# Gated cross-attention with a mixture of experts: the turned maxima copied by ScalarE, and the first tiles' entries loaded behind the last maxima

## The diff under test

ScalarE empties the bank of every "mt" unit, with a scaled copy into `mrow`; VectorE no longer does. The "max" products run over the 48 rows of a head that hold its queries and keys, not over 64, so there is no old row to add. At the start ScalarE makes the tanh ahead of the first such copy. On SyncE the job that loads the entries of tiles 0 to 7 moves behind the job of the last group's maxima (from planned slot 53.0 to 57.15), and on GpSimd the first four gathers move from slot 54.8 to 59.0, just ahead of the scatters of the third batch.

```diff
         def copied(unit):
-            return unit[0] in ("xt", "at", "xt2")
+            return unit[0] in ("xt", "at", "xt2", "mt")
...
-            jobs.append((rank_slot(1) + 8.2, 4, first_entries, B - 1, 0))
+            jobs.append((placed_slot(NG * B - 1) + 0.05, 4, first_entries, B - 1, 0))
             jobs.append((rank_slot(B - 2) + 4, 4, next_entries, B - 1, 0))
...
-            jobs.append((rank_slot(1) + 10, 4, first_gathers, NX))
+            jobs.append((rank_slot(B - 2) + 0.2, 4, first_gathers, NX))
...
             def copy_unit(u):
                 act.wait_ge(s_fill, number[u] + 1)
+                if u[0] == "mt":
+                    if u[1]:
+                        act.wait_ge(s_mrow[u[2]], 32 * u[1])
+                    nc.scalar.activation(mrow[:, u[2], :], WB[0:G, number[u] % NB, :], ACT.Copy,
+                                         scale=1.0 / MSCALE).then_inc(s_copied, 1)
+                    return
...
-            copy_units(first_units)
+            copy_units([u for u in first_units if u[0] == "xt"])
             act.wait_ge(s_small, 16 * 4)
             nc.scalar.activation(tg[:, :], gains[:, :], ACT.Tanh).then_inc(s_tanh, 1)
+            copy_units([u for u in first_units if u[0] != "xt"])
             first_deviation(TT, TILES)
...
-                elif kind == "mt":
-                    g = u[2]
-                    if b:
-                        dve.wait_ge(s_mrow[g], 32 * b)
-                    if b:
-                        last = nc.vector.scalar_tensor_tensor(out=mrow[:, g, :], in0=src[0:G, :],
-                                                              scalar=1.0 / MSCALE, in1=mrow[:, g, :],
-                                                              op0=ALU.mult, op1=ALU.add)
-                    else:
-                        last = nc.vector.tensor_scalar(mrow[:, g, :], src[0:G, :], 1.0 / MSCALE, None, ALU.mult)
...
-                    head = slice(64 * r, 64 * (r + 1))
+                    head = slice(64 * r, 64 * r + KS_ROWS)
                     last = nc.tensor.matmul(dst, QS[head, pair, P * tt:P * (tt + 1)],
                                             KS[head, pair, :], start=True, stop=True)
```

## The computation

```python
# x (4, 512, 256), ctx (4, 512, 256); 16 heads of 16; 8 experts, 2 for each token
q = einsum('btf,hfd->bhtd', layernorm(x), Wq) + bq          # keys and values likewise, of ctx
attn = softmax(einsum('bhtd,bhsd->bhts', q, k) / sqrt(16))   # over s
x = x + tanh(g_xattn) * ((attn @ v) @ Wo.T + bo)
h = layernorm(x)
weights = softmax(top_2(h @ gate))                           # scattered over the 8 experts
y = sum_n weights[n] * ((silu(h @ w0[n]) * (h @ w1[n])) @ wo[n])
x = x + tanh(g_ffn) * y
```

## Where the time went without the edit

| | before |
|---|---|
| median of 3 runs | 543.68 us (543.03 to 545.16) |
| profiled execution, own time | 544.08 us |
| its span | 542.3 us |
| TensorE busy | 460.4 us (85%) |
| VectorE busy | 390.5 us (72%) |
| ScalarE busy | 258.3 us (48%) |
| GpSimd busy | 225.8 us (42%) |
| mean granted TensorE clock | 0.944 of full speed |

### One profiled run, no edit

One profiled execution on the slowest core, in us unless ns is written; L12 is line 12 of the kernel. 1 busy time (PEld: TensorE's weight loads), 2 busy tenths in 40 slices (PEclk: granted clock), 3 DMA queues, 4 the chain that ended last, 5 costly groups with the idle time before them and its releaser, 6 DMA issues.

```text
span 542.3 us, 9106 instructions
## 1 busy us (share of the span) xinstructions
PE 460.4 (85%) x2730; PEld 217.2 (40%) x2730; DVE 390.5 (72%) x887; ACT 258.3 (48%) x323; POOL 225.8 (42%) x186
## 2 busy tenths in 40 slices
PE   3777998889988689978898497899979999999992
PEld 1411223222334122433123132566655666666661
DVE  8789787998778888798887654676864666555551
ACT  2203676985675784876577477232311222222220
POOL 6402252442322366232345206243554666755433
PEclk9955999999989899999689889999999999999997
DMA  8423114331344141234130211234244444444322
GB/s 270 127 80 87 50 42 128 116 107 40 92 109 146 54 107 41 61 116 129 24 102 2 72 47 8 24 82 95 20 41 41 61 62 77 63 66 70 50 30 30
DMA packets 33694, 40.23 MB, mean 74 GB/s; under 512 B 12625, under 2 KB 25745, under 8 KB 33649
## 3 DMA queue, kind: packets, MB, share of 16 engines
q0 software_dynamic: 12544, 24.95, 22.2%
q1 hardware_dynamic: 21104, 14.71, 10.7%
HBM read 23.25 MB, written 10.02 MB: 61 GB/s over the span
## 4 chain that ended last, share of the span: by engine, by line
PE 46%; DVE 24%; issue 10%; DMA 10%; POOL 4%; SPq 2%; ACT 2%; POOLq 1%; ACTq 0%
DVE mx L992 12%; PE PV L1228 7%; PE WB L1142 6%; DMA out<-E,filled 5%; PE WB L1157 4%; PE SC L1114 4%; PE SC L1115 3%; PE SC L1116 3%; PE SC L1214 2%; PE WB L1178 2%; DVE xn L776 2%; PE WB L1168 2%; DMA entry_by_slot<-entry,slot 2%; DVE nat L977 2%; PE WB L1280 2%
## 5 line engine op out<-in xcount | busy, mean ns | idle before, releaser
L992 DVE TENSOR_REDUCE mx<-WB 128x1 f32<-128x512 f32 x256 | 161.3, 682 | 26.8 <-PE WB L1157 25.9
L682 ACT ACTIVATE E<-SC 128x1024 f32<-128x1024 f32 x128 | 125.6, 1023 | 68.3 <-PE SC L1214 67.8
L511 POOL TENSOR_TENSOR WE<-stage,WE 128x1024 f16<-128x1024 f32 x24 | 51.0, 2124 | 138.7 <-ACT stage L654 138.7
L1157 PE MATMUL WB<-KS,QS 64*128 64x512 f16 x256 | 78.5, 424 | 27.9 <-DVE mx L992 21.0
L596 POOL DMA_INDIRECT out<-E,filled x39 | 61.8, 1584 | 71.0 <-ACT E L712 39.5
L1228 PE MATMUL PV<-E,V 128*17 128x512 f32 x512 | 72.5, 640 | 1.2 <-ACT E L682 0.8
L1062 DVE CAST nat<-WB 128x256 f16<-128x256 f32 x39 | 16.5, 424 | 69.8 <-PE WB L1259 68.0
L705 ACT ACTIVATE E<-SC 128x512 f32<-128x512 f32 x39 | 23.3, 597 | 89.6 <-PE SC L1116 89.6
L1214 PE MATMUL SC<-QS,KS 64*128 64x512 f16 x256 | 58.5, 401 | 8.4 <-DMA QS<-small 6.1
L1157 PEld LDWEIGHTS WB<-KS,QS 64*128 64x128 f16 x256 | 18.0, 95 | 118.3 <-DVE mx L992 76.2
L1114 PE MATMUL SC<-WE,nat 128*128 x156 | 59.3, 380 | 3.3 <-DVE nat L1064 1.7
(11 more groups left out here) (151 smaller groups left out, 719.9 us busy)
## 6 DMA issues: line engine op xcount, KB each, us to landing
stage<-in_w POOLq DMA_DIRECT2D x16, 512.0 KB, 4.2
stage<-in_wo POOLq DMA_DIRECT2D x8, 512.0 KB, 4.4
KS<-nat SPq DMA_DIRECT2D x96, 32.0 KB, 2.3
QS<-nat SPq DMA_DIRECT2D x96, 32.0 KB, 2.0
c<-in_ctxT POOLq DMA_DIRECT2D x4, 512.0 KB, 5.9
out<-X SPq DMA_DIRECT2D x4, 512.0 KB, 3.5
rows_by_token<-xn SPq DMA_DIRECT2D x4, 512.0 KB, 4.4
X<-in_x SPq DMA_DIRECT2D x1, 1536.0 KB, 10.9
```

Of the source, the lines that this page charges most:

```text
L511: nc.gpsimd.tensor_tensor(WE[:, e, 2 * m + 1, :], part_stage(n), WE[:, e, 2 * m, :], ALU.subtract).then_inc(s_wsplit, 1)
L682: nc.scalar.activation(E[:, n % 4, :, :], SC[:, n % 2, :, :], ACT.Exp, scale=SCORE_SCALE).then_inc(s_exp, 1)
L992: last = nc.vector.reduce_max(mx[:, g % 2, tt, (j % 2) * 2 + j // 2:(j % 2) * 2 + j // 2 + 1], src, AX_X)
L1157: last = nc.tensor.matmul(dst, QS[head, pair, P * tt:P * (tt + 1)], KS[head, pair, :], start=True, stop=True)
```

## Expected

Attention, with TensorE and VectorE both about 85% busy, then the expert tiles on TensorE set the end in turn. Sum: 543.7 - 5.8 (SyncE's queue) - 2.7 (copy) = 535.2 us, 8 in 10 between 531.0 and 539.5 us.

## Timing with the edit

Run time went down by 0.77%.

The changed kernel takes 540.24 us (median of 12 runs, 537.39 to 541.85) beside 544.35 us (12 runs, 541.84 to 546.0) for the kernel before: a ratio of 0.9923, with a 95% interval of 0.9907 to 0.994. That is 4.1 us faster. The forecast was 8.5 us, and 540.24 us lies above the range.

A forecast was written before the change was run, and what follows sets the result against it.

The forecast's parts named there:

- the order on SyncE's queue: Largest term: in the last batch, the maxima of group 2 wait behind eight entry loads, idling TensorE 6.06 us.
- The stall: TensorE's 6.06 us wait before the scores, group 2 of the last batch; removing it was counted as 5.8 us.
- the waits that return: At those scores, some of what the 6.06 us wait hid was to return, so the gain was 5.8 us.
- The copy: Second term, attention stage: moving VectorE's copy of the turned maxima to ScalarE was to gain 2.7 us net.
- the 11 us that VectorE copied: Copies of turned maxima, 0.67 to 0.68 us each over 16 groups; only part on the path, TensorE binding as often.
- a copy on ScalarE stands ahead of an exponential: Attention stage: copies cost about 0.6 us, ahead of exponentials waiting 58.2 us for scores; some free their bank later.
- the start, which the forecast held unchanged: Start of the kernel: claimed to be unchanged, with no gain or loss counted there.
- The product over 48 rows: Maxima product on TensorE: claimed to cost the same with 48 rows.
- The feared late tile 0: Start of the expert tiles: entries loaded late delay tile 0 by the 6 us just won; slower overall given 0.02.
- the loads of its entries: SyncE before tile 0: eight loads of 1.1 us, issued from about 312 us, end near 321 us, in time.
- ScalarE's copies stall TensorE by 1 us in each of 16 groups: Attention stage: ScalarE's late release of the bank stalls TensorE about 1 us per group; slower overall given 0.02.
- The 547 us: Whole kernel, strongest opposite case: late bank releases plus tile 0 delayed 6 us give about 547 us; slower given 0.02.

## Afterwards

### Why the prediction was wrong in size and right in direction

**The main cause of the measured gain is the order on SyncE's queue.** Before the change SyncE issued eight entry loads from 299.68 to 308.24 us, while the maxima of group 2 of the last batch, ready at 298.8 us, waited behind them; TensorE stood still for 6.06 us. With the entries and the first gathers moved alone, the kernel took 0.9904 (0.9884 to 0.9924) and, on another occasion, 0.9942 (0.9919 to 0.9966) of the time before, that is 5.2 and 3.1 us less (5.1 and 4.0 us by the medians); the whole change was 0.9923, 0.9933 and 0.9935. With the copy moved to ScalarE alone the ratio was 0.999 (0.9973 to 1.0008). This part of the forecast had its mechanism right.

**The stall was sized at 5.8 us and gave about 4.** The wait itself, 6.06 us, is gone, but the waits that return, which the forecast put at some 0.3 us, were about 2 us. The stretch from the transpose of the maxima of group 2 of the last batch to that of group 3 was 21.04 and 20.80 us in the two traces with the stall, and 16.94, 18.38, 16.35, 15.29, 16.83 and 16.83 us in six traces without it and without spare work: 20.92 less a mean of 16.77 makes 4.2 us. While TensorE stood still, VectorE had normalised the third batch. Without the stall TensorE waits for that work: 1.19 to 1.70 us for a maximum behind it and 0.73 us for the rows, in all six traces. TensorE's clock does not account for the shortfall, since it was as low with the stall: the mean granted clock from 295 to 315 us was 0.83 in both traces with it, and eight products right behind it took 1.81 and 1.91 us where at full clock they take 1.05. In five of the six traces without it the clock was 0.91, 0.83, 0.91, 0.91 and 0.91. In the sixth it was 1.00, and there the stretch was 15.29 us, 5.6 us less than with the stall. So a gain near the forecast came once, and then some 1.5 us of it from the clock: the same kernel with the same waits took 16.83 us in a trace where the clock fell.

**The copy was sized at 2.7 us and gave nothing that can be measured.** This is the step that failed most. It was a net figure: only part of the 11 us that VectorE copied lies on the path, and ScalarE's copies were let go almost free, since ScalarE waits for scores anyway. The copy moved alone measured 0.8 us between the medians, with an interval that includes zero. Beside the moved entries it lay on the other side, by 0.8 us (539.74 us against 538.96 us) and, on another occasion, by 2.3 us (539.91 us against 537.62 us, with intervals that overlap). By traces too: the transpose of the maxima of group 2 of the last batch, just before the stall, starts at 296.18, 295.11 and 294.63 us where VectorE copies, and at 295.11, 295.15, 295.44, 297.07 and 295.94 us where ScalarE does.

**The reason, by two pairs of runs: VectorE's relief is worth something, and ScalarE's copies take it back.** With ScalarE's copies kept and VectorE given a wait and a spare operation of 0.68 us at each of the 16 banks of transposed maxima, the kernel took 542.89 us where the changed kernel took 539.74 us on the same chip. The two intervals, 0.9973 to 1.0033 and 0.991 to 0.996, do not overlap. So the relief is worth 3.2 us by the medians and 3.7 us by the ratios, more than the 2.7 us that were to remain after ScalarE's price. A second pair gives that price: the kernel with VectorE loaded by the spare operation and ScalarE copying took 542.89 us, the one with VectorE copying and ScalarE free took 538.96 us, and 3.9 us lie between them, 3.3 us by the ratios. These two intervals, 0.9973 to 1.0033 and 0.9919 to 0.9966, do not overlap either. Gain and price are of one size, and the forecast counted hardly anything for the price. It argued that a copy on ScalarE stands ahead of an exponential that waits for scores anyway, 58.2 us in that stage; ScalarE's idle time was no measure of what its copies cost. The spare operation reads other data than the old copy did, so both numbers are those of a load like it. How far they scatter between chips is not known: on another one, 5.0 us lay between the kernel with the spare maximum and the changed kernel with one group's copy given back to VectorE.

**More than half of the relief lies at one place, the start, which the forecast held unchanged.** VectorE sat idle for 1.19 us there until TensorE had turned the first maxima, and then copied them for 0.68 us. From that turn to the second set of score products it was 15.02 to 15.03 us in the three traces where VectorE copies, 13.14 to 13.16 us in the five where only ScalarE does, and 15.13 and 15.14 us with the spare operation. That is 1.9 us for one wait and one copy; the other 15 copies together are left with 1 to 2 us.

**What of the price is seen in the rows, and what stays open.** TensorE waits for the copy itself for 0.60 us behind group 2 of the last batch, since ScalarE had first waited 2.97 us for the variances of the third batch. That the lateness at this one place costs the whole difference is refuted: with this group's copy given back to VectorE the wait vanished, and the ratio stayed at 0.9936 (0.9912 to 0.996). From 45 to 300 us the waits named for ScalarE's copies were 0.2 to 0.8 us in all, and in the changed kernel the maxima products got 2.1 us of waits for exponentials in one trace and 1.0 us in another. Part of the rest may go with TensorE's clock. Between the turns of groups 0 and 1 of the second batch (near 103 and 119 us) the five traces in which only ScalarE copies need 16.2 to 16.5 us at a mean granted clock from 105 to 120 us of 0.89; where VectorE copies it is 15.1 us at 1.00, twice, and 15.7 us at 0.89. Over whole executions the mean granted clock was 0.935 and 0.937 on one chip where ScalarE copies, beside 0.943 and 0.944 where VectorE does; 0.938 beside 0.940 and 0.942 on another; 0.940 beside 0.945 on a third. As an estimate from these means, some 0.005 less is 5 us more at the lower level, of which at most half is lost, up to 2.7 us. Whether the lower clock is the cause of the price or only goes with it was not isolated, and neither was how the 3.3 to 3.9 us divide over the groups.

**What held.** The product over 48 rows cost what 64 rows did, as forecast (413 ns for 408). The feared late tile 0 did not come: it started at 329.17 us after the change and at 334.30 us before, though the loads of its entries ran from 316.11 to 324.27 us, 3 to 4 us later than forecast. Nor did ScalarE's copies stall TensorE by 1 us in each of 16 groups. (The 547 us given for this case do not follow: 16 us and 6 us on top of 535.2 us make 557 us.)

### What to carry to other kernels

Look first at a queue that does its jobs in order, for a job that waits or is long ahead of one that the critical engine needs; moving it is cheap and was all of the net gain here. Of a removed stall, subtract the work that other engines did under its cover, and read it from the same timeline. An operation costs its engine the wait for its input too: at the start a copy of 0.68 us cost 1.9 us. When an operation goes from a busy engine to one that idles for the critical path, count its price there as you count the gain here, and when two parts are changed at once, time each alone.

### What the runs showed of the hardware

The same instructions at the same place took 15.29 and 16.83 us in two traces of one kernel, because the granted clock of TensorE was 1.00 in one and 0.66 in the five us behind the same waits in the other. The Trainium skill, "TensorE: Matmul & The Clock Gate", section "What's actually happening", says that the clock has the two levels of 1.2 and 2.4 GHz and that, at the start of a kernel, the point of change varies from run to run. The traces agree on the levels, with 1.05 and 1.91 us for the same eight products, and show such a variation in the middle of a kernel as well.

A VectorE copy of 4 rows of 512 float32 elements from SBUF to float16 took 0.42 us alone and up to 2.24 us where it started during a subtraction of GpSimd of 2.12 us. A maximum over the same rows took 0.68 us in all 16 places, eight of which overlap with such a subtraction. The Trainium skill, "SBUF — State Buffer", section "Who interferes with whom", says that VectorE in a mode with two ports and GpSimd exclude each other for a whole instruction; the 2.24 us agree with it. A load for a test should therefore be an operation whose time does not depend on its neighbours.
